# Sixteen more matmuls of zeros on TensorE, between the first and the second projection of an eight-core attention kernel

## The chip, the cores and the metric

The kernel runs on all eight cores of one Trainium2 chip, in two dies of four cores (cores 0 to 3 and 4 to 7). No core talks to another: each takes one of the two batch elements and 4 of the 16 heads. The time is device microseconds of the slowest core, the median over runs. Each core has TensorE (PE), VectorE (DVE), ScalarE (ACT), GpSimd (POOL) and a queue for transfers (SP). The engines run their own instruction lists in order and meet through semaphores.

## The reference, cut to what matters

```python
x = L0_attn_x                               # (2, 1024, 256)
xn = _layernorm(x, axis=-1)
x = x + _L0_attn_ref(xn, Wq, Wkv_down, Wk_up, Wv_up) + _L0_ffn_ref(xn, weight)

# _L0_attn_ref: 16 heads of 16
q = x @ Wq
c_kv = x @ Wkv_down
k = c_kv @ Wk_up
v = c_kv @ Wv_up
# rotate 12 of the 16 dims of q and k by position, then
scores = einsum('bhqd,bhkd->bhqk', qf, kf) * scale      # causal
out = einsum('bhqk,bhkd->bhqd', softmax(scores), v)

# _L0_ffn_ref: blocks of 128 of x and weight go through fp8 e4m3 and back
out = x_deq @ w_deq.T
```

## The kernel before, in words

A core holds 1024 rows of x as 8 tiles of 128 rows, in 4 chunks of two tiles (chunk c holds tiles 2c and 2c+1). The order of the work on every engine is written out by hand in the strings `PE_STEPS`, `ACT_STEPS`, `DVE_STEPS` and `POOL_STEPS` (L100 to L129); a step's name is followed by its numbers, so `A.1` is the projection of chunk 1 and `xn.5` normalizes tile 5. The steps that matter here:

- `warm.n` on PE (L668): n matmuls of a zeroed 128x128 against a zeroed 128x512 in bf16, into PSUM bank 7, which nobody reads at that time. `warm.n.k` first waits for the k-th load of x. The kernel before issues 27 of them. The memset of `zeros_bf` (L517) is all that they need.
- `fold` (L672): the two key and value weight matrices are multiplied into `wfold`, once.
- `stats`, `aggr`, `root` (on ACT), `recip`, `square`, `cube`, `rstd` and `xn` on DVE: layer norm. `xn.i` is L551.
- `xt.c` on PE (L684): four f32 transposes of the normalized chunk c; they wait for both of the chunk's `xn`. The result is copied out of PSUM by ACT (L454) for chunks 0, 1 and 3 and by DVE (L574) for chunk 2.
- `A.c` on PE (L695): the projection of chunk c to q, k and v, eight PE records of f32 matmuls; it waits for the copy of `xt.c`.
- `prod.c` on DVE (L566, L567, L569): the products of the rotation; it waits for `A.c`. Behind it `sum.c` (L304), `rest.c` (L308) and `last.c` (L313) on POOL or DVE build q and k in three bf16 parts, `dup.c` (L464) and `val.c` (L458, values to SBUF) are on ACT, and `val.c` waits for `prod.c`.
- `turn.c.t` on PE (L712): 24 bf16 transposes of queries or keys of chunk c, copied out by ACT (L468) or DVE (L585); it waits for `dup.c` and `last.c`.
- `s.i.u` on PE (L729 where there is a diagonal, L738): score blocks of tile i for the row maximum, which DVE takes (L593). Units 0, 1 and 2 of these wait for `val.0`, `val.1` and `val.2`, whose PSUM banks they take over.
- Later: `t` (L760, scores again, transposed), their exponential on ACT, `pv` (L782), and the quantized product (`xdt`, `ffn`).

On DVE the order around the change is `xn.4`, `xn.5`, `amax.1`, `xn.6`, `xt.2` (the copy), `amax.2`, `xn.7`, `prod.1`, `amax.3`, three `scale` (L637), three `qinv` (L642), `prod.2`, `last.1`, then three score blocks, `max.0`, `low.0`, `sum.2`, `prod.3`. On PE it is `A.0`, `xt.1`, `xt.2`, `A.1`, `turn.0.0`, `turn.0.1`, `A.2`, `s.1.1`, `s.1.0`, `s.0.0`, `xt.3`, `turn.1.0`, `turn.1.1`, `A.3`.

Of the kernel before, what the change touches and what calls it, by code (L numbers as in the profile page):

```python
# [95 lines left out]
def chunk_tiles(c):  # L96
# [1 line left out]


PE_STEPS = """  # L100
    warm.9 fold warm.6 warm.8.1 xt.0 warm.2 warm.2 A.0 xt.1 xt.2 A.1 turn.0.0 turn.0.1 A.2 s.1.1 s.1.0 s.0.0 xt.3
    turn.1.0 turn.1.1 A.3 s.2.2 s.2.0 shift.0 s.3.3 s.3.2 t.0.0.2 t.0.0.0 t.0.1.0 s.3.0 s.3.1 turn.2.0 s.2.1 turn.2.1
    xdt.0 s.5.2 s.4.0 shift.1 s.5.1 pv.0.0 s.5.4 t.1.2.2 t.1.0.0 t.1.2.0 s.4.1 s.4.2 t.1.0.2 s.5.0 pv.0.1 t.1.1.0
    s.5.5 s.4.4 pv.1.0 s.4.3 t.1.3.0 t.1.3.2 s.5.3 ot.0 turn.3.0 pv.1.1 turn.3.1 pv.1.2 wt s.6.2 s.6.5 s.6.0 shift.2
# [774 lines left out]
```

How the kernel before makes its waits and increments, by code:

```python
        def misc_free(eng, e):  # L266
            if misc_at[e]:
                eng.wait_ge(misc_drained, misc_at[e])
# [1 line left out]
        def misc_full(eng, e):  # L270
            eng.wait_ge(misc_filled, misc_at[e] + 1)
# [1 line left out]
        def misc_done(eng, e):  # L273
            eng.wait_ge(misc_drained, misc_at[e] + 1)
# [4 lines left out]
        def tbank_free(eng, e):  # L279
            n = len(T_BANKS)
            if tbank_at[e] >= n:
                eng.wait_ge(t_drained[tbank_at[e] % n], tbank_at[e] // n)
# [1 line left out]
        def tbank_full(eng, e):  # L284
            eng.wait_ge(t_filled, tbank_at[e] + 1)
# [1 line left out]
        def tbank_done(eng, e):  # L287
            n = len(T_BANKS)
            eng.wait_ge(t_drained[tbank_at[e] % n], tbank_at[e] // n + 1)
# [11 lines left out]
        def join_sines(eng, tensor_tensor, c):  # L301
            eng.wait_ge(products_ready, c + 1)
            turning = split[:, c, :, 0, NOPE:HEAD_DIM]
            tensor_tensor(turning, turning, by_sin[:, c, :, :], ALU.add).then_inc(rot_ready[c], 1)
# [1 line left out]
        def split_rest(eng, tensor_tensor, c):  # L306
            eng.wait_ge(rot_ready[c], 1)
            tensor_tensor(split[:, c, :, 2, :], split[:, c, :, 0, :],
                          split[:, c, :, 0, :].bitcast(BF16)[:, :, 1::2], ALU.subtract).then_inc(rest_ready[c], 1)
# [1 line left out]
        def split_last(eng, tensor_tensor, c):  # L311
            eng.wait_ge(rest_ready[c], 1)
            tensor_tensor(split[:, c, :, 3, :], split[:, c, :, 2, :],
                          split[:, c, :, 2, :].bitcast(BF16)[:, :, 1::2], ALU.subtract).then_inc(last_ready[c], 1)
```

## Time and profile before

| | |
|---|---|
| median of 3 runs | 71.74 us (71.73 to 75.72) |
| profiled execution | 71.29 us, span of its slowest core 69.5 us |
| spans of the eight cores | 68.7 to 69.5 us |
| PE busy | 59.1 us (85%), 749 records |
| DVE busy | 50.1 us (72%) |
| ACT, POOL busy | 38.7 us, 35.7 us |
| on the chain that ended last | PE 68%, DVE 25% |

The profile was taken on core 1. Times in a timeline are counted from that core's first instruction. A busy time is the share of the span in which the engine had an instruction in flight. Successive records of one engine overlap by some tens of nanoseconds, on PE by more, so that the start of the next record tells what a group costs, rather than the end of the last. "PEclk" and "granted clock" are the share of full speed at which TensorE's clock ran, 1.00 for 2.4 GHz and 0.50 for 1.2 GHz.

### The profile page before, as it was taken

The page shows a single profiled execution, that of the slowest core. Times are in us where ns is not written, and L with a number is a line of the kernel's source. Part 1 is how long each engine was busy: PE and PEld are TensorE (multiplying, and loading weights), DVE is VectorE, ACT ScalarE, POOL GpSimd, SP SyncE. Part 2 cuts the span into 40 slices and gives each one's busy share as a digit, 9 for nine tenths or more (in the row PEclk, how much of TensorE's full clock was granted, in tenths as well). Part 3 has the DMA queues.
Part 4 walks back from the last instruction along what each step waited for, and adds up shares of the span by engine and source line. Part 5 has one row for each costly group of instructions (what it writes and reads, how often), then busy time and mean ns, then how long its engine had stood idle before and what let it go on. Part 6 is the DMA issues. An engine that isn't in the chain of part 4 may idle for free.

```text
span 69.5 us, 1987 instructions; the slowest of 8 cores (68.7 to 69.5 us)
## 1 busy us (share of the span) xinstructions
PE 59.1 (85%) x749; PEld 36.6 (53%) x749; DVE 50.1 (72%) x145; ACT 38.7 (56%) x81; POOL 35.7 (51%) x57
## 2 busy tenths in 40 slices
PE   2999999123999799898699997999999998999920
PEld 1326467022979488474255572675544466676500
DVE  2051899899999697999999999999992622202740
ACT  0802017186207237896249963699945888896310
POOL 5400005844905987699498957995301100267820
PEclk9999999999569999999999999999999999999996
DMA  0789510000000000000000000000001000000040
GB/s 0 212 106 301 183 38 0 0 5 0 0 0 9 0 0 0 0 0 9 0 0 0 0 9 0 0 9 0 9 0 38 0 0 9 0 0 9 0 94 19
DMA packets 2425, 1.84 MB, mean 27 GB/s; under 512 B 1512, under 2 KB 2024, under 8 KB 2408
## 3 DMA queue, kind: packets, MB, share of 16 engines
q1 hardware_dynamic: 2064, 1.56, 9.0%
q10 hardware_dynamic: 352, 0.16, 0.8%
q8 instruction: 6, 0.10, 0.6%
q14 instruction: 3, 0.02, 0.1%
HBM read 1.46 MB, written 0.26 MB: 25 GB/s over the span
## 4 chain that ended last, share of the span: by engine, by line
PE 68%; DVE 25%; issue 2%; ACT 1%
PE ps L782 13%; DVE block_max L593 12%; PE ps L668 12%; PE ps L760 10%; PE ps L695 10%; PE ps L738 7%; PE ps L712 3%; PE ps L684 3%; DVE xn L551 3%; PE ps L821 2%; PE ps L729 2%; PE ps L791 2%; DVE qk L585 2%; PE ps L672 2%; PE ps L808 2%
## 5 line engine op out<-in xcount | busy, mean ns | idle before, releaser
L593 DVE TENSOR_REDUCE block_max<-ps 128x1 f32<-128x512 f32 (+2 forms) x36 | 22.6, 684 | 0.5 <-PE ps L738 0.3
L495 ACT ACTIVATE probs<-ps 128x512 f32<-128x512 f32 x36 | 19.5, 598 | 4.4 <-PE ps L760 3.7
L738 PE MATMUL ps<-qk 96*128 96x512 bf16 (+2 forms) x56 | 12.5, 304 | 0.8 <-DVE qk L585 0.8
L782 PE MATMUL ps<-probs,v_sb 128*17 128x128 f32 (+1 forms) x216 | 12.7, 313 | 0.0
L760 PE MATMUL ps<-qk 104*128 104x128 bf16 (+1 forms) x108 | 11.8, 237 | 0.2 <-ACT qk L483 0.2
L381 POOL TENSOR_SCALAR_AFFINE_SELECT probs<-probs 128x512 f32<-128x512 f32 x8 | 5.0, 634 | 9.6 <-ACT probs L495 9.6
L760 PEld LDWEIGHTS ps<-qk 104*128 104x128 bf16 x108 | 7.7, 97 | 4.3 <-issue 2.7
L668 PE MATMUL ps<-zeros_bf 128*128 128x512 bf16 x27 | 8.4, 472 | 1.2 <-DVE zeros_bf L517 1.2
L389 POOL TENSOR_TENSOR scaled<-xn,qinv 128x512 f32<-128x512 f32 x4 | 4.2, 1041 | 7.9 <-DVE qinv L642 7.7
L695 PE MATMUL ps<-wfold,xt_sb 128*128 128x192 f32 x32 | 7.4, 383 | 0.0
L397 POOL TENSOR_TENSOR summed<-scaled,raised 128x512 f32<-128x512 f32 (+1 forms) x5 | 5.8, 1156 | 2.4 <-DVE raised L320 2.3
L695 PEld LDWEIGHTS ps<-wfold,xt_sb 128*128 128x128 f32 x32 | 6.3, 225 | 0.6 <-issue 0.4
L738 PEld LDWEIGHTS ps<-qk 96*128 96x128 bf16 x56 | 4.9, 97 | 3.2 <-DVE block_max L593 1.4
L684 PE MATMUL ps<-ident,xn 128*128 128x128 f32 x16 | 3.0, 316 | 3.9 <-DVE xn L551 3.9
L653 DVE TENSOR_TENSOR ffn_sb<-ps,unit_scale 128x256 f32<-128x256 f32 x4 | 1.7, 422 | 6.3 <-PE ps L821 6.3
L412 POOL TENSOR_TENSOR quantized<-summed,raised 128x512 bf16<-128x512 f32 x4 | 5.1, 1273 | 1.9 <-PE ps L808 1.9
L668 PEld LDWEIGHTS ps<-zeros_bf 128*128 128x128 bf16 x27 | 2.9, 115 | 5.2 <-issue 2.4
L782 PEld LDWEIGHTS ps<-probs,v_sb 128*17 128x17 f32 x216 | 4.1, 96 | 2.6 <-issue 1.1
L468 ACT COPY qk<-ps 96x512 f32<-96x512 f32 x6 | 3.3, 583 | 3.7 <-PE ps L712 3.7
L524 DVE BATCH_NORM_STATS2 stats<-xs 128x6 f32<-128x256 f32 x8 | 3.3, 412 | 2.8 <-DMA xs<-x 2.8
L729 PE MATMUL ps<-late_keys,ident_bf 128*128 128x128 bf16 (+2 forms) x16 | 4.4, 277 | 0.7 <-ACT v_sb L458 0.5
L551 DVE TENSOR_SCALAR xn<-xs,moments,rstd 128x256 f32<-128x256 f32 x8 | 4.7, 594 | 0.0
(78 smaller groups left out, 83.2 us busy)
## 6 DMA issues: line engine op xcount, KB each, us to landing
xs<-x SPq DMA_DIRECT2D x3, 256.0 KB, 5.8
xs<-x SPq DMA_DIRECT2D x2, 128.0 KB, 3.2
out<-out_sb SPq DMA_DIRECT2D x3, 64.0 KB, 1.7
table_sb<-table SPq DMA_DIRECT2D x1, 112.0 KB, 5.8
wkdv_sb<-wkdv ACTq DMA_DIRECT2D x1, 96.0 KB, 3.3
wfold<-wq ACTq DMA_DIRECT2D x1, 64.0 KB, 5.7
w_sb<-wffn SPq DMA_DIRECT2D x1, 64.0 KB, 5.5
qk<-ones SPq DMA_DIRECT2D x1, 64.0 KB
```

Source lines behind the costliest of these rows:

```text
L397: nc.gpsimd.tensor_tensor(work_of(summed, c), work_of(scaled, c), work_of(raised, c), ALU.add)\
L412: nc.gpsimd.tensor_tensor(work_of(quantized, c), work_of(summed, c), work_of(raised, c), ALU.subtract).then_inc(rounded, 1)
L495: tbank_inc(nc.scalar.activation(probs[:, k % PR, h:h + heads, 0:n * P], ps[:, tbank(e), :].rearrange("p (h n) -> p h n", h=heads), ACT.Ex ...
L551: nc.vector.tensor_scalar(xn[:, i, :], xs[:, i, :], moments[:, i, 0:1], rstd[:, i:i + 1], ALU.subtract, ALU.mult).then_inc(xn_ready, 1)
L593: nc.vector.tensor_reduce(block_max[:, i, h:h + heads, max_slot(unit)], ps[:, b, :].rearrange("p (h n) -> p h n", h=heads), axis=AX.X, op= ...
L668: nc.tensor.matmul(ps[:, M_BANK, :], zeros_bf[:, 0:P], zeros_bf[:, :], start=True, stop=True)
L684: ins = nc.tensor.transpose(ps[:, tbank(e), (a * CT + t) * P:(a * CT + t + 1) * P], xn[:, c * CT + t, a * P:(a + 1) * P], ident[:, :])
L695: ins = nc.tensor.matmul(projection(c)[:, t, :], xt_sb[:, c, a, t * P:(t + 1) * P], wfold[:, a, :], start=(a == 0), stop=(a == EH - 1))
L729: nc.tensor.matmul(to, ident_bf[:, :], late_keys[:, :].unsqueeze(1).to_broadcast([P, heads, P]), start=True, stop=False, skip_group_check= ...
L738: ins = nc.tensor.matmul(to, qk[0:SPLIT_ROWS, 0, i // CT, h0 + k, q0:q0 + P], keys, start=not has_diagonal, stop=True, skip_group_check=True)
L760: ins = nc.tensor.matmul(ps[:, tbank(e), k * n * P:(k + 1) * n * P], qk[:, 1, j // CT, h0 + k, j % CT * P:(j % CT + 1) * P], qk[:, 0, i // ...
L782: ins = nc.tensor.matmul(ps[32 * h:32 * h + VC, O_BANK, at:at + n * P], v_sb[:, j, h, :], probs[:, k % PR, h, 0:n * P], start=(q == 0), st ...
```

## The change

Two steps are added to the string that orders TensorE: `warm.11` behind `A.0` and `warm.5` between `xt.1` and `xt.2`. Neither waits for anything. No other string, tile, buffer or wait is changed.

```diff
--- before.py
+++ after.py
@@ -98,7 +98,7 @@
 PE_STEPS = """
-    warm.9 fold warm.6 warm.8.1 xt.0 warm.2 warm.2 A.0 xt.1 xt.2 A.1 turn.0.0 turn.0.1 A.2 s.1.1 s.1.0 s.0.0 xt.3
+    warm.9 fold warm.6 warm.8.1 xt.0 warm.2 warm.2 A.0 warm.11 xt.1 warm.5 xt.2 A.1 turn.0.0 turn.0.1 A.2 s.1.1 s.1.0 s.0.0 xt.3
```

On TensorE, behind the first projection (`A.0`, the first L695 row here), the instruction list differs in this piece; a row is a run of equal instructions, L684 are the transposes `xt`, L668 the zeros, L712 `turn.0`:

```order
 L668 MATMUL ps<-zeros_bf 128x512 x4
 L695 MATMUL ps<-wfold,xt_sb 128x192 x4
-L684 MATMUL ps<-ident,xn 128x128 x8
+L668 MATMUL ps<-zeros_bf 128x512 x11
+L684 MATMUL ps<-ident,xn 128x128 x4
+L668 MATMUL ps<-zeros_bf 128x512 x5
+L684 MATMUL ps<-ident,xn 128x128 x4
 L695 MATMUL ps<-wfold,xt_sb 128x192 x4
 L712 MATMUL ps<-ident_bf,split 32x128 x48
```

The eight transposes, which stood together, now have five matmuls of zeros between their halves and eleven ahead of them; the lists of DVE, ACT, POOL and SP are the same in both.

## Rows read from the trace of the kernel before

**Rows 1.** Cores: us from first to last instruction, mean granted TensorE clock.

```profile
core 0: 69.5 us, clock 0.951
core 1: 69.5 us, clock 0.966
core 5: 68.8 us, clock 0.964
```

**Rows 2.** The chain that ended last, core 1: start us, us, what.

```profile
17.00 1.11 PE ps L684 x4
18.11 2.52 PE ps L695 x8
20.63 1.00 PE ps L712 x48
21.63 1.51 PE ps L695 x8
...
23.16 0.04 DVE split L566
```

**Rows 3.** PE windows of one us, core 1: us, busy (x), PEclk, DMA share, GB/s.

```profile
16.00:17.00 1.00, 0.00 (x1) 1.00 0.00 0
17.00:18.00 1.00, 1.00 (x5) 0.52 0.00 0
20.00:21.00 1.00, 1.00 (x27) 0.78 0.00 0
```

**Rows 4.** The same, core 0.

```profile
14.00:15.00 1.00, 0.66 (x4) 0.94 0.04 8
21.00:22.00 1.00, 1.00 (x18) 0.65 0.00 0
```

**Rows 5.** PE timeline, core 1: start, us, engine, line, operation, count, [idle before].

```profile
1.24 4.02 PE L668 MATMUL ps<-zeros_bf 128*128 128x512 bf16 x9 [1.24 <-DVE zeros_bf L517]
...
9.58 0.60 PE L684 MATMUL ps<-ident,xn 128*128 128x128 f32 x4
10.02 1.03 PE L668 MATMUL ps<-zeros_bf 128*128 128x512 bf16 x4
10.95 1.54 PE L695 MATMUL ps<-wfold,xt_sb 128*128 128x192 f32 x8
15.22 0.65 PE L684 MATMUL ps<-ident,xn 128*128 128x128 f32 x4 [2.73 <-DVE xn L551]
17.00 1.11 PE L684 MATMUL ps<-ident,xn 128*128 128x128 f32 x4 [1.12 <-DVE xn L551]
17.91 2.72 PE L695 MATMUL ps<-wfold,xt_sb 128*128 128x192 f32 x8
20.55 1.07 PE L712 MATMUL ps<-ident_bf,split 128*32 128x128 bf16 x48
21.56 1.57 PE L695 MATMUL ps<-wfold,xt_sb 128*128 128x192 f32 x8
...
24.27 0.39 PE L729 MATMUL ps<-late_keys,ident_bf 128*128 128x512 bf16 x1 [0.48 <-ACT v_sb L458]
```

**Rows 6.** DVE timeline, core 1.

```profile
20.27 0.40 DVE L551 TENSOR_SCALAR xn<-xs,moments,rstd 128x256 f32<-128x256 f32 x1
20.66 0.42 DVE L566 TENSOR_TENSOR split<-ps,table_sb 128x256 f32<-128x256 f32 x1
...
22.32 0.31 DVE L642 RECIPROCAL qinv<-unit_scale 128x4 f32<-128x4 f32 x3
23.16 0.42 DVE L566 TENSOR_TENSOR split<-ps,table_sb 128x256 f32<-128x256 f32 x1 [0.53 <-PE ps L695]
...
27.87 0.42 DVE L566 TENSOR_TENSOR split<-ps,table_sb 128x256 f32<-128x256 f32 x1 [0.40 <-PE ps L695]
```

**Rows 7.** PE and DVE timelines, core 0.

```profile
19.63 1.90 PE L712 MATMUL ps<-ident_bf,split 128*32 128x128 bf16 x48
23.17 0.42 DVE L566 TENSOR_TENSOR split<-ps,table_sb 128x256 f32<-128x256 f32 x1 [1.46 <-PE ps L695]
27.87 0.42 DVE L566 TENSOR_TENSOR split<-ps,table_sb 128x256 f32<-128x256 f32 x1 [0.79 <-PE ps L695]
```

**Rows 8.** DVE timeline, core 5.

```profile
22.48 0.42 DVE L566 TENSOR_TENSOR split<-ps,table_sb 128x256 f32<-128x256 f32 x1 [0.37 <-PE ps L695]
27.18 0.42 DVE L566 TENSOR_TENSOR split<-ps,table_sb 128x256 f32<-128x256 f32 x1 [1.13 <-PE ps L695]
```

## The prediction

> **What bounds the kernel now.** I read the cores first. Core 0 and core 1 both span 69.5 us, though core 0 had a lower mean clock [rows 1]; that says that the clock matters somewhere, and where is the first question. The chain that ended last on core 1 runs on DVE up to 17.00 us (the layer norm that `xt.2` waits for) and from there on PE: four transposes, `A.1`, `turn.0` and `A.2` take 1.11, 2.52, 1.00 and 1.51 us, and then DVE's `prod.2` starts at 23.16 [rows 2]. In this piece PE is what is waited for.
>
> The windows tell why it takes so long. Core 1's clock stands at 1.00 up to 17.00, falls there to 0.50, and is back within 20 to 21 us [rows 3]. What PE did before the fall: nothing from 12.49 (10.95 + 1.54) to 15.22, four transposes of 0.65, and again nothing for 1.12 us [rows 5]. On core 0 the same two stretches lie about a microsecond earlier, its clock falls just before 15 us, and it comes back only within 21 to 22 [rows 4]. The same work at the two levels, core 1 [rows 5]: the projection 2.72 (`A.1`) against 1.54 and 1.57 (`A.0`, `A.2`), four transposes 1.11 against 0.60 and 0.65; the 48 of `turn.0` 1.90 on core 0 against 1.07 on core 1 [rows 5, 7].
>
> The second question is what of this PE time the end sees. DVE waits 0.53 us before `prod.2` on core 1, 1.46 on core 0 and 0.37 on core 5 [rows 6 to 8]. From `prod.2` to `prod.3` it is 4.71 us on core 1, 4.70 on core 0 and 4.70 on core 5, and from `prod.3` to the end of the span 41.6 us on all three (69.5 - 27.87 twice, 68.8 - 27.18) [rows 1, 6 to 8]. So behind `prod.2` nothing gives way: the end of a core is the start of its `prod.2` plus 46.3 us. The whole forecast is where `prod.2` will start.
>
> **The change part by part.**
>
> *Eleven zeros behind `A.0`.* Four of them held PE from 10.02 to 10.95, 0.23 us each, at full clock [rows 5]. Eleven take 2.56 us. Put behind the end of `A.0` at 12.49, they end at 15.05, and `xt.1` starts at 15.22 when its input comes: 0.17 us to spare, rather more since PE records overlap. Cost nothing, covered by the idle 2.73 us. If the clock were low there, one would cost 4.02 / 9 = 0.45 us [rows 5] and eleven 4.9, 2.2 over the gap. The clock is at 1.00 in all of this stretch, so I take 0.23.
>
> *Five zeros between `xt.1` and `xt.2`.* `xt.1` holds PE 0.44 us (from `xt.0` at 9.58 to the next at 10.02), so they start at 15.66, take 5 x 0.23 = 1.16, and end at 16.82, ahead of `xt.2` at 17.00 by 0.18. Cost nothing if the clock is up. On core 0, where it fell before its second stretch, they would cost 2.2 and run over; that is a rival below. Their LDWEIGHTS run beside the matmuls, within the 0.23. Nobody waits for the zeros, and they write a bank that no one reads until the first `shift`.
>
> *The clock from 17.00 on.* With 16 zeros the two stretches leave PE idle for about 0.2 and 0.2 us instead of 2.73 and 1.12. That zeros keep the clock up is what the start shows: nine took 0.45 each, only zeros and `fold` followed, and from 10.02 on they take 0.23 [rows 5]. So I take full clock from 17.00: `xt.2` 0.44, `A.1` 1.54, `turn.0` 1.07, `A.2` 1.57, all together 4.62, and `A.2` ends at 21.62 at the latest, 1.5 us earlier than the 23.13 of now.
>
> *What of it DVE can take.* This is the cap. DVE runs `prod.1` at 20.66, 0.39 us after `xn.7` began and with no wait shown [rows 6]; at most 0.07 of that is the late end of `A.1` (on less disturbed cores the step is about 0.32). Everything ahead of it on DVE is bound by DVE alone. Behind it come `amax.3` and six small ones, the last of which ends at 22.63 [rows 6]. So `prod.2` cannot start before 22.63 - 0.07 = 22.56, while PE will be ready at 21.62: PE gets a microsecond in hand that nobody uses. Of the 1.5 us that PE gains, **0.60 us** (23.16 - 22.56) reach `prod.2` on core 1. Bounds: 0.53, DVE's idle time alone, and 0.67 if successive records overlap by another 0.07.
>
> *What is late next.* After `prod.2` the path to `prod.3` goes over `val.2` on ACT, which `s.0.0` waits for [rows 5], and then PE without a gap. All of it hangs on `prod.2` and moves with it. `s.1.0` now has to wait for `val.1`, which ACT reaches only after POOL's part of chunk 1; that is about 22.7, still ahead of `val.2`. DVE then has 0.40 us of idle before `prod.3` [rows 6], which can take up a collision of `last.1` with POOL. So I carry 0.60 to the end.
>
> *Sum over cores.* Core 1: 69.5 - 0.60 = 68.9. Core 0 has waited 1.46 and gains that and more, 68.0; core 5 gains 0.37, 68.4. Core 1 stays the slowest. Profiled execution: 71.29 - 0.60 = **70.69**. The median of the runs is 71.74, 0.45 above it. The clocks of the cores fall at other moments on each core, so the slowest core of a run without a profile may be a late one (as core 1) with a long low stretch (as core 0); such a core would give up between 0.60 and 1.6 us (1.46 and the late `prod.1`). If all of the 0.45 is that, the time after is again about 70.7; if none is, 71.14. I take **70.9**.
>
> **The rivals.**
>
> *R1, nothing reaches the end.* The 0.60 us is eaten by what DVE meets when its instructions move against POOL's, or the slowest core was bound by something that the profiled one does not show. For it: 0.6 us is small, and a DVE instruction that meets POOL's can cost that. Against it: three cores with different waits have the same 46.3 us behind `prod.2`. Time 71.3 to 71.8.
>
> *R2, the low clock costs the median more than the profile shows.* The slowest core of most runs is a late one that stays low as long as core 0 did; it gets 1.6 us back: 71.74 - 1.6 = 70.1, faster by over 2%. For it: the 0.45 us between profile and median. Against: two runs agree at 71.73 and 71.74.
>
> *R3, the zeros don't hold the clock.* Then it falls where it does now. On core 0, before 15 us, the five zeros come at 0.45, 2.2 us from about 14.8 on, to 17.0, against `xt.2` at 16.03 now: core 0 is 1.0 us later, 70.5 in span, 72.3 in the profiled execution. Against it: the kernel's own start.
>
> *R4, the hole only moves, slower.* PE, now early, has a new idle stretch behind `A.2`: it ends about 21.6, `s.1.1` takes about 0.4, `s.1.0` waits to 22.7, `s.0.0` to 24.27 - 0.60 = 23.67. That is about 1.4 us idle in 2.1. If the clock falls on this, `xt.3`, `turn.1` and `A.3` run at the low level, +0.46 (1.11 - 0.65), +0.83 (1.90 - 1.07) and +1.15 (2.72 - 1.57), all on the path to `prod.3`: +2.4, and net of 0.60 it is +1.8: 73.1 in the profiled execution, 73.5 against the median. It decides for slower as soon as the clock is low for `turn.1` and `A.3` both. For it: less work in the stretch that now is full. Against: on core 1 the clock held through 2.73 idle plus four transposes and fell only in the second gap [rows 3, 5]; and the work just ahead of the new gap is dense.
>
> The Trainium skill (TensorE: Matmul & The Clock Gate, Part 4: PE-mode transpose) says that transposes do not count as busy for the clock in the same way and do not reach the full level. By that rule `turn.0`, in the middle of the dense piece, would be a gap too, and R4 would come true. The trace agrees only in part: the 48 transposes do run at both levels, 1.90 and 1.07 us [rows 5, 7], and whether they count in holding it no row here shows.
>
> **How the numbers follow.** Forecast (0.5 to 1.1 us gained, 70.6 to 71.2): 0.66. R1: 0.16. R2: 0.08. R3: 0.04, inside 2%. R4: 0.06. A measurement of this kernel can tell about 2% (1.4 us) from no change; so faster is R2, 0.08; slower is R4, 0.06; the rest, 0.86, is within 2%. The forecast's own range is 70.6 to 71.2. To hold 8 in 10 it has to take in R1 and part of R2: 70.3 to 71.9.
>
> **What would show it.** In the profile after: granted clock 1.00 on every core from 12 to 24 us; L668 eleven in about 2.6 us and five in 1.2; `xt.1` and `xt.2` starting as soon after their `xn` as now; L695 near 1.55 and L684 near 0.6 for all chunks; `A.2` ending near 21.6 on a core as late as core 1, and DVE without idle time before `prod.2`; a gap on PE instead, before `s.1.0` and `s.0.0`; span minus `prod.2` still 46.3. The forecast is wrong if `prod.2` starts later than 22.7 on such a core, if the clock falls anywhere before 30 us, or if the 46.3 us do not hold.

## The result and the profile after

The changed kernel takes 71.07 us, the median of five runs (71.05 to 72.73), against 71.73 us for the kernel before on the same chip. The ratio is 0.9923, with a 95% interval from 0.9901 to 0.9946: 0.8% faster, or 0.55 us by the ratio and 0.66 by the medians, which is clear of noise and below 2%. The prediction was 70.9 us, between 70.3 and 71.9. The profiled execution took 71.07 us, where 70.69 was forecast, with a span of 69.3 on its slowest core. That is now core 4; the rows below are from it unless they say otherwise. (The 72.73 us, and 75.72 us of the kernel before, are disturbed runs, which the ratio leaves out.)

The cores of the profiled execution, to be held against [rows 1]:

```profile
core 0: 68.5 us, clock 0.994
core 3: 68.9 us, clock 0.997
core 4: 69.3 us, clock 0.994
```

No core's mean clock is below 0.99 any more; they were 0.949 to 0.967. In windows of one microsecond the granted clock is 1.00 on all eight cores from 10 to 32 us, where [rows 3, 4] had 0.50. Three of these windows, core 4:

```profile
14.00:15.00 1.00, 0.95 (x4) 1.00 0.00 0
17.00:18.00 1.00, 0.96 (x8) 1.00 0.00 0
20.00:21.00 1.00, 1.00 (x9) 1.00 0.00 0
```

PE's timeline on core 4, for [rows 5]:

```profile
12.41 2.54 PE L668 MATMUL ps<-zeros_bf 128*128 128x512 bf16 x10
15.32 0.66 PE L684 MATMUL ps<-ident,xn 128*128 128x128 f32 x4 [0.36 <-DVE xn L551]
15.81 1.24 PE L668 MATMUL ps<-zeros_bf 128*128 128x512 bf16 x5
17.09 0.66 PE L684 MATMUL ps<-ident,xn 128*128 128x128 f32 x4
17.58 1.47 PE L695 MATMUL ps<-wfold,xt_sb 128*128 128x192 f32 x8
...
18.98 1.07 PE L712 MATMUL ps<-ident_bf,split 128*32 128x128 bf16 x48
...
19.98 1.57 PE L695 MATMUL ps<-wfold,xt_sb 128*128 128x192 f32 x8
...
22.74 0.28 PE L729 MATMUL ps<-late_keys,ident_bf 128*128 128x256 bf16 x1 [0.86 <-ACT v_sb L458]
...
24.07 0.39 PE L729 MATMUL ps<-late_keys,ident_bf 128*128 128x512 bf16 x1 [0.82 <-ACT v_sb L458]
```

The zeros fill the two stretches and delay nothing: from `xt.0` to `xt.1` it is 5.65 us on core 4 and was 5.64 on core 1 (15.22 - 9.58), and from `xt.1` to `xt.2` it is 1.77 and was 1.78 (17.00 - 15.22). (One record of the eleven is missing in this trace.) `A.1` takes 1.47 in place of 2.72, and `A.2` ends at 21.55. PE is then idle in a new place, twice, waiting for `val.1` and `val.2` of ACT. DVE on core 4 and on core 3, for [rows 6]; the first piece is core 4:

```profile
22.04 0.76 DVE L637 TENSOR_SCALAR unit_scale<-amax 128x4 f32<-128x4 f32 x3
22.71 0.36 DVE L642 RECIPROCAL qinv<-unit_scale 128x4 f32<-128x4 f32 x3
22.99 0.39 DVE L566 TENSOR_TENSOR split<-ps,table_sb 128x256 f32<-128x256 f32 x1
...
27.66 0.42 DVE L566 TENSOR_TENSOR split<-ps,table_sb 128x256 f32<-128x256 f32 x1 [1.13 <-PE ps L695]
```

Core 3:

```profile
22.11 0.31 DVE L637 TENSOR_SCALAR unit_scale<-amax 128x4 f32<-128x4 f32 x3
22.38 0.31 DVE L642 RECIPROCAL qinv<-unit_scale 128x4 f32<-128x4 f32 x3
22.61 0.40 DVE L566 TENSOR_TENSOR split<-ps,table_sb 128x256 f32<-128x256 f32 x1
```

`prod.2` (L566) has no wait ahead of it any more on any core: it starts when DVE comes to it. But DVE comes to it 5.46 us after `xt.2` on core 3 (22.61 - 17.15), and 5.90 on core 4. The difference is nearly all in one group, the three `scale`, 0.31 against 0.76 us. What they meet is GpSimd's `rest.1` (L308), first core 4, then core 3:

```profile
22.16 0.61 POOL L308 TENSOR_TENSOR split<-split 128x256 f32<-128x256 f32 x1
...
22.23 0.65 POOL L308 TENSOR_TENSOR split<-split 128x256 f32<-128x256 f32 x1
```

The three `scale` of core 4 begin at 22.04 and last to 22.80; two of them take 0.16 and 0.17 us and one takes 0.61, which ends only when GpSimd's 0.61 us are over. On core 3 none takes longer than 0.17, and the same GpSimd instruction took 0.65 in place of 0.61. In both cases `rest.1` begins 0.12 us after the first `scale`; why it is DVE that waits on one core and not on the other, these rows do not show. In the profile of the kernel before, the three `scale` took 0.31 us on all eight cores.

A useful measure from here on is the time from the start of `xt.1`, which comes when the core's input and its layer norm are done, to the end of the core's span. It takes out that cores get their input at different times (in this execution 13.90 to 15.38 us). Before, it was 54.3 us on cores 1 and 3, 55.24 on core 0, 55.08 on core 7 and 53.96 to 54.05 on the rest. After, it is 53.5 on six cores and 54.0 on cores 1 and 4, those with the long `scale`.

### The profile page after: what moved, and what is told of

It is laid out like the page before. It is cut to its first block, busy times and chain, and to the rows that moved or that the text cites. A ratio compares the mean times of both kernels' runs of the same rounds, so it can differ in the third digit from the quotient of the medians.

```text
span 69.3 us, 2018 instructions; the slowest of 8 cores (67.9 to 69.3 us)
## 1 busy us (share of the span) xinstructions
PE 61.1 (88%) x764; PEld 36.5 (53%) x765; DVE 49.6 (72%) x145; ACT 38.8 (56%) x81; POOL 36.1 (52%) x57
## 4 chain that ended last, share of the span: by engine, by line
PE 60%; DVE 34%; issue 1%; ACT 1%
PE ps L782 13%; DVE block_max L593 12%; PE ps L668 12%; PE ps L760 10%; PE ps L738 7%; DVE xn L551 5%; PE ps L695 4%; DVE amax L632 3%; DVE split L566 2%; PE ps L821 2%; PE ps L729 2%; DVE qk L585 2%; PE ps L791 2%; PE ps L672 2%; PE ps L808 2%
## 5 line engine op out<-in xcount | busy, mean ns | idle before, releaser
L668 PE MATMUL ps<-zeros_bf 128*128 128x512 bf16 x42 | 12.3, 441 | 1.3 <-DVE zeros_bf L517 1.2
L668 PEld LDWEIGHTS ps<-zeros_bf 128*128 128x128 bf16 x43 | 4.5, 109 | 6.8 <-issue 2.6
L695 PE MATMUL ps<-wfold,xt_sb 128*128 128x192 f32 x32 | 6.1, 335 | 0.0
L695 PEld LDWEIGHTS ps<-wfold,xt_sb 128*128 128x128 f32 x32 | 5.1, 190 | 0.6 <-issue 0.4
L712 PE MATMUL ps<-ident_bf,split 128*32 128x128 bf16 x192 | 4.6, 220 | 0.0
```

The source lines that it names most:

```text
L668: nc.tensor.matmul(ps[:, M_BANK, :], zeros_bf[:, 0:P], zeros_bf[:, :], start=True, stop=True)
L695: ins = nc.tensor.matmul(projection(c)[:, t, :], xt_sb[:, c, a, t * P:(t + 1) * P], wfold[:, a, :], start=(a == 0), stop=(a == EH - 1))
```

## The experiments

All ratios are against the kernel before, on the same chip, with their 95% intervals.

### Only the eleven, only the five

```diff
-warm.2 A.0 warm.11 xt.1 warm.5 xt.2 A.1
+warm.2 A.0 warm.11 xt.1 xt.2 A.1
```

> Only the eleven matmuls of zeros behind the first projection; the 1.12 us gap between the transposes of chunks 1 and 2 stays empty. Theory A (the clock fell because of the two stretches taken together, and filling the longer is enough): granted clock 1.00 through 12 to 24 us, prod.2 on DVE 5.46 to 5.90 us after xt.2 as in the changed kernel, time 71.1 us. Theory B (the second gap is what tips the clock): low on some cores from about 17 us, DVE waits for PE before prod.2 again, 71.5 to 71.8 us.

Measured: 70.92 us, ratio 0.9875 (0.9842 to 0.9908). The clock is 1.00 on all cores from 12 to 24 us, and from `xt.1` to the end it is 53.5 us on six cores and 53.9 on two. Theory A holds: with the long stretch filled, the clock outlasts the gap of 1.1 us. Core by core this is what the changed kernel has (53.5 and 54.0), so the five zeros add nothing to the eleven. That the ratio is below 0.9923 does not make this kernel the faster one: the changed kernel itself had 0.989 when it ran again on another chip (below).

```diff
-warm.2 A.0 warm.11 xt.1 warm.5 xt.2 A.1
+warm.2 A.0 xt.1 warm.5 xt.2 A.1
```

> Only the five matmuls of zeros ahead of xt.2; the 2.73 us stretch behind the first projection stays empty. Theory A: on cores whose clock fell before 15 us in the kernel before, it falls again, the five zeros then run at 0.45 us each, 2.2 us in place of a gap of 1.1, and xt.2 starts about 1 us late there; cores whose clock fell later keep it. The slowest core decides: 71.5 to 72.7 us, no gain. Theory B: the clock is kept on all cores and the time is that of the changed kernel, 71.1 us.

Measured: 70.77 us, ratio 0.9888 (0.9863 to 0.9914). The mechanism of theory A is there, and its time is wrong. Three cores (2, 3 and 6) kept the clock. On the other five it fell between 14 and 16 us. Windows of core 1:

```profile
14.00:15.00 1.00, 0.89 (x5) 0.79 0.00 0
15.00:16.00 1.00, 1.00 (x4) 0.50 0.00 0
16.00:17.00 1.00, 1.00 (x5) 0.50 0.00 0
17.00:18.00 1.00, 1.00 (x6) 0.51 0.00 0
18.00:19.00 1.00, 1.00 (x8) 1.00 0.00 0
```

And its PE timeline:

```profile
14.11 0.72 PE L684 MATMUL ps<-ident,xn 128*128 128x128 f32 x4 [2.73 <-DVE xn L551]
14.62 2.34 PE L668 MATMUL ps<-zeros_bf 128*128 128x512 bf16 x5
16.76 1.06 PE L684 MATMUL ps<-ident,xn 128*128 128x128 f32 x4
17.61 1.65 PE L695 MATMUL ps<-wfold,xt_sb 128*128 128x192 f32 x8
```

The five zeros take 2.34 us at the low clock and `xt.2` comes 0.87 us late (2.65 behind `xt.1` in place of 1.78), near the microsecond that was expected. But the clock is back at 18 us, during `A.1`, which takes 1.65. In the kernel before, core 0 had it back only past 21. This core ends 54.0 us after its `xt.1`, where core 7 of before, whose `xt.1` also came near 14 us, took 55.08. So zeros that come too late to keep the clock still bring it back sooner, and that is worth more than the delay that they cause. The core with the latest input and the longest span of this execution (core 2, `xt.1` at 15.27 us, span 68.8) was one of the three that kept it; core 4, which lost it, was at 68.7.

### Less filler

```diff
-warm.2 A.0 warm.11 xt.1 warm.5 xt.2 A.1
+warm.2 A.0 warm.6 xt.1 xt.2 A.1
```

> The kernel before with only six matmuls of zeros behind the first projection, 1.3 us of work in the stretch of 2.73, and the second gap empty. If less filler is enough to hold the clock: 1.00 from 12 to 24 us on all cores and 70.9 us as with eleven. If not: it falls on some cores near 17 us as in the kernel before, those cores have prod.2 6.0 us or more behind xt.2 instead of 5.46, and the slowest of them gives 71.2 to 71.7 us.

Measured: 71.41 us (70.73 to 71.84), ratio 0.9939 (0.9891 to 0.9986). The two longest of the six executions, 71.81 and 71.84 us, ended on cores with a mean clock of 0.951: with six zeros an execution can still come out as long as the kernel before (71.67 on this chip), and the two medians stand at 0.996. Three cores kept the clock, five lost it near 16 us. The cores of the profiled execution:

```profile
core 1: 69.1 us, clock 0.965
core 3: 68.4 us, clock 1.000
core 5: 69.3 us, clock 0.966
```

On core 1 PE was idle for 1.44 us, did four transposes, and was idle for 1.11: it lost the clock, and `prod.2` came 6.04 us after `xt.2`. On core 3 the same two gaps, 1.44 and 1.11, did not lose it. The same instructions at the two levels, core 1:

```profile
17.70 2.58 PE L695 MATMUL ps<-wfold,xt_sb 128*128 128x192 f32 x8
...
22.83 0.42 DVE L566 TENSOR_TENSOR split<-ps,table_sb 128x256 f32<-128x256 f32 x1 [0.49 <-PE ps L695]
```

Core 3:

```profile
16.73 1.47 PE L695 MATMUL ps<-wfold,xt_sb 128*128 128x192 f32 x8
...
22.14 0.40 DVE L566 TENSOR_TENSOR split<-ps,table_sb 128x256 f32<-128x256 f32 x1
```

All five cores that lost the clock wait 0.30 to 0.54 us for PE ahead of `prod.2`; none of the three that kept it waits. From `xt.1` to the end it is 53.9 to 54.2 us on the five and 53.5 on core 0; cores 3 and 4 kept the clock and still have 53.9, for there the three `scale` took 0.76 us. With six, then, it depends on the core and the execution whether the clock holds; with eleven, it held on every core of all eight profiles.

### More filler than the gap holds

```diff
-warm.11 xt.1 warm.5 xt.2 A.1
+warm.11 xt.1 warm.9 xt.2 A.1
```

> Nine instead of five matmuls of zeros ahead of xt.2, 0.86 us more than the gap holds, so xt.2 and the second projection come about 0.8 us later at full clock. Theory (DVE caps the gain, PE is 1.1 us ahead of prod.2): A.2 ends about 0.3 us before DVE is ready, nothing changes, 71.1 us. Rival (PE is what prod.2 waits for, as before the change): prod.2 0.8 us later, 71.9 us.

Measured: 70.61 us, ratio 0.9873 (0.9842 to 0.9904). On core 6, the slowest, `xt.2` came at 17.71, 2.43 us after `xt.1` and so 0.66 late, and `prod.2` came 7.24 after `xt.1` (22.52 - 15.28), where core 3 of the changed kernel has 7.23. Nothing was lost.

```diff
-warm.11 xt.1 warm.5 xt.2 A.1
+warm.11 xt.1 warm.15 xt.2 A.1
```

> Fifteen instead of five matmuls of zeros ahead of xt.2, 2.15 us more than the gap holds, all at full clock. Theory (PE has 1.1 us in hand ahead of prod.2, and no more): xt.2 about 2.1 us late against the changed kernel, prod.2 1.0 us later (6.5 us behind xn.5 instead of 5.5), 71.7 to 72.1 us, as slow as the kernel before. Rival (PE's place does not matter here): 70.9 us.

Measured: 71.67 us, ratio 1.0 (0.9982 to 1.0018). The clock is up all the time, and the whole gain is gone. PE and DVE on core 1:

```profile
15.86 3.40 PE L668 MATMUL ps<-zeros_bf 128*128 128x512 bf16 x15
19.09 0.60 PE L684 MATMUL ps<-ident,xn 128*128 128x128 f32 x4
```

```profile
23.54 0.42 DVE L566 TENSOR_TENSOR split<-ps,table_sb 128x256 f32<-128x256 f32 x1 [0.32 <-PE ps L695]
```

`xt.2` is 1.96 us late, and `prod.2` starts 8.18 us after `xt.1`, 0.95 later than undisturbed; DVE waits for PE again. The two runs bracket what PE has in hand: 0.66 us cost nothing, 1.96 cost 0.95, so it is about a microsecond. Core 5 of this run had the long `scale` (0.76), and its `prod.2` came 8.22 us after `xt.1` against 8.17 or 8.18 on the others: where DVE has to wait for PE anyway, the meeting costs next to nothing.

### Using the microsecond: DVE's order

```diff
 DVE: -xn.7 prod.1 amax.3 scale.3 scale.2 scale.1 qinv.2 qinv.1 qinv.3 prod.2 last.1
 DVE: +xn.7 prod.1 prod.2 amax.3 last.1 scale.3 scale.2 scale.1 qinv.2 qinv.1 qinv.3
 ACT: -turn.0.1 dup.1 val.1 val.2
 ACT: +turn.0.1 val.1 dup.1 val.2
```

> The changed kernel with DVE's prod.2 moved ahead of amax.3, the three scale and the three qinv, and ScalarE's val.1 ahead of dup.1, so that the microsecond PE has in hand is used. Theory (DVE's order, not PE, starts prod.2): prod.2 starts about 21.6 on a core with xt.2 at 17.1 instead of 22.6 to 23.0, prod.3 about 1 us earlier, limited by DVE's 1.0 us of idle time before it; 70.0 to 70.3 us. Rival (GpSimd's row of work from 21.5 to 28 us then is late for chunk 2): 70.6 to 71.1 us.

Measured: 70.71 us, ratio 0.9875 (0.9853 to 0.9898), not told apart from the changed kernel as it ran again below (0.989). From `xt.1` to the end it is 53.4 to 53.5 us on all eight cores: the `scale` are short on all of them, and no more than that is gained. `prod.2` does start a microsecond earlier, but `prod.3` does not follow. DVE on core 4, the slowest:

```profile
21.50 0.42 DVE L566 TENSOR_TENSOR split<-ps,table_sb 128x256 f32<-128x256 f32 x1 [0.17 <-PE ps L695]
...
26.01 1.20 DVE L304 TENSOR_TENSOR split<-split,by_sin 128x192 f32<-128x192 f32 x1
27.13 0.41 DVE L566 TENSOR_TENSOR split<-ps,table_sb 128x256 f32<-128x256 f32 x1
```

`sum.2` (L304) took 1.20 us, where it took 0.35 on core 4 of the changed kernel. It began at 26.01, and GpSimd had begun its `vq.1` at 25.95:

```profile
25.95 1.05 POOL L389 TENSOR_TENSOR scaled<-xn,qinv 128x512 f32<-128x512 f32 x1
```

The rival of this run, that GpSimd takes it back, had the right size (70.6 to 71.1) but not the mechanism: GpSimd was not late, it stood in DVE's way.

The same order without any zeros:

> The kernel before, without any added zeros, with DVE's prod.2 moved ahead of amax.3, scale and qinv, and val.1 ahead of dup.1. Theory (before the change PE at the low clock is what prod.2 waits for): prod.2 still starts when A.2 ends, about 6.1 us after xt.2 on a core whose clock fell at 17 us, 7.1 where it fell before 15; the time is that of the kernel before, 71.4 to 71.7 us. Rival (DVE's order was the bound all along and the clock is a bystander): as the same order with the zeros, 70.7 us.

Measured: 71.81 us, ratio 1.002 (1.0003 to 1.0037). The order by itself gives nothing. The execution that was profiled took 108.93 us and is not read here; another one was profiled:

> A profile of the new order without zeros. Theory: the clock falls as in the kernel before, DVE waits about 1.5 us or more for PE ahead of prod.2 (it stands in front of amax.3, scale and qinv now), prod.2 5.9 to 7.1 us behind xt.2, and these instructions come later instead. Rival: prod.2 under 5 us behind xt.2.

Measured: 71.71 us in a single run, and on core 4 of its profile:

```profile
23.22 0.42 DVE L566 TENSOR_TENSOR split<-ps,table_sb 128x256 f32<-128x256 f32 x1 [1.75 <-PE ps L695]
```

DVE stands 1.75 us in front of `prod.2`, which comes 6.13 us after `xt.2`, and the clock is low from 17 to 21 us on this core. Without the clock the order has nothing to use.

### Moving DVE's instructions away from GpSimd's

The changed kernel ran once more beside the next one, with the same text and no edit:

> The changed kernel itself on the same chip as the next one: ratio to the kernel before 0.987 to 0.993; from xt.1 to the end of a core 53.5 us, or 53.9 to 54.0 on a core where the three scale on DVE meet GpSimd's rest.1.

Measured: 70.81 us, ratio 0.989 (0.9863 to 0.9918). From `xt.1` to the end 53.5 us on five cores and 53.9 to 54.0 on cores 0, 3 and 5. Core 5 was the slowest, at 69.1 us.

```diff
 DVE, against the order above:
-prod.2 amax.3 last.1 scale.3 ... qinv.3 s.1.1 s.1.0 s.0.0 max.0 low.0 sum.2 prod.3
+prod.2 amax.3 last.1 sum.2 scale.3 ... qinv.3 s.1.1 s.1.0 s.0.0 max.0 low.0 prod.3
```

> The changed kernel with prod.2 ahead of amax.3, val.1 ahead of dup.1, and DVE's sum.2 moved from behind low.0 to behind last.1, so that it no longer meets GpSimd's vq.1 (in the kernel with the first two alone sum.2 took 1.20 us instead of 0.35). Theory (that meeting took back what the new order had given): prod.3 0.7 us earlier, from xt.1 to the end of a core 52.7 to 53.1 us instead of 53.5, 70.0 us. Rival (another meeting of DVE and GpSimd takes its place): 53.4 us, 70.7 us.

Measured: 70.49 us, ratio 0.9849 (0.9823 to 0.9875); 53.3 us from `xt.1` to the end. The rival is right for the most part. `sum.2` is short again, and now the three `scale` meet GpSimd's `add.w`, core 3:

```profile
23.43 0.34 DVE L304 TENSOR_TENSOR split<-split,by_sin 128x192 f32<-128x192 f32 x1
23.70 0.84 DVE L637 TENSOR_SCALAR unit_scale<-amax 128x4 f32<-128x4 f32 x3
...
23.76 0.76 POOL L397 TENSOR_TENSOR summed<-scaled,raised 64x256 f32<-64x256 f32 x1
```

```diff
-prod.1 prod.2 amax.3 last.1 sum.2 scale.3 scale.2 scale.1 qinv.2 qinv.1 qinv.3
+prod.1 scale.2 scale.1 prod.2 amax.3 scale.3 last.1 sum.2 qinv.2 qinv.1 qinv.3
```

> As the kernel with sum.2 behind last.1, and scale.2 and scale.1 moved ahead of prod.2 and scale.3 ahead of last.1, away from GpSimd's additions (they had taken 0.84 us there instead of 0.31). Theory (what is left between the second and the fourth projection is DVE's meetings with GpSimd): prod.3 0.5 us earlier, from xt.1 to the end of a core 52.7 to 52.9 us instead of 53.3, 69.9 to 70.1 us. Rival (once more the meeting moves to the next instruction): 53.2 us, 70.4 us.

Measured: 70.01 us (70.00 to 70.12), ratio 0.977 (0.9755 to 0.9786). From `xt.1` to the end it is 52.85 us on core 3 (68.2 - 15.35). DVE there:

```profile
21.38 0.22 DVE L637 TENSOR_SCALAR unit_scale<-amax 128x4 f32<-128x4 f32 x2
21.62 0.42 DVE L566 TENSOR_TENSOR split<-ps,table_sb 128x256 f32<-128x256 f32 x1
...
23.00 0.20 DVE L637 TENSOR_SCALAR unit_scale<-amax 128x4 f32<-128x4 f32 x1
23.11 0.41 DVE L313 TENSOR_TENSOR split<-split 128x256 f32<-128x256 f32 x1
23.45 0.35 DVE L304 TENSOR_TENSOR split<-split,by_sin 128x192 f32<-128x192 f32 x1
...
26.38 0.42 DVE L566 TENSOR_TENSOR split<-ps,table_sb 128x256 f32<-128x256 f32 x1 [0.16 <-PE ps L695]
```

All are at their short durations, and `prod.3` starts 11.03 us after `xt.1`, against 11.91 on core 3 of the changed kernel and 12.65 on core 1 of the kernel before. This version beats both: 2.3% faster than before.

## Why the prediction was right, and where it was off

*What bounds.* Right. The end of a core is the start of its `prod.2` plus 46.3 us in the kernel after too: 69.3 - 22.99 on core 4, 68.9 - 22.61 on core 3. From `prod.3` on it stays at 41.5 to 41.7 on every core of every profile that was read but the last version's, where it is 41.8 to 41.9.

*Eleven and five zeros, cost nothing.* Right, and with more room than was reckoned: 0.36 us ahead of `xt.1`, not 0.17.

*The clock.* Right on all eight cores. That it is the clock that gives the gain, and not something else about the order on PE, is shown by the run with six zeros: with one and the same instruction list the five cores that lost the clock took 2.4 to 2.65 us for `A.1` and had the old distance from `xt.2` to `prod.2` (5.84 to 6.11), with DVE waiting for PE, and the three that kept it took 1.47, without a wait. The new order of DVE without any zeros gave nothing (1.002), and the fifteen kept the clock and lost the gain because they hold up `xt.2`.

*A.2 ends at 21.62.* It ended 4.46 us after `xt.2` (21.55 - 17.09); the forecast was 4.62, as an upper bound.

*The cap by DVE.* Right as a mechanism: the runs with nine and fifteen zeros show the microsecond that PE has in hand. Its size was off by core. The term was 5.56 us from `xt.2` to `prod.2`; measured are 5.45 or 5.46 on six cores and 5.90 on two. So a core like core 1 of before (6.16) gains 0.70, or only 0.26, both outside the bounds that were given, 0.53 and 0.67. One of the signs that were named for a wrong forecast came: on core 4, as late as core 1 was, `prod.2` starts at 22.99, later than 22.7. What was overlooked is in the step "what of it DVE can take": it took DVE's idle 0.53 us as pure gain and the DVE instructions ahead of `prod.2` at the times that they had before. With the idle time goes the cover for a meeting of the three `scale` with GpSimd's `rest.1`: it costs 0.44 us, which 0.53 us of waiting would have hidden, as the 0.32 us in the run with fifteen zeros nearly did. Now it shows at the end on the cores on which it happens. (In the profile of the kernel before it happened on none, so there the gap hid nothing yet.) In both profiles of the changed kernel the slowest core is one of these. R1 was therefore partly true: something of DVE and GpSimd ate part of the 0.6, though the forecast put the possible meeting at `last.1`, behind `prod.2`. There the change did away with one: `last.1` took 0.76 to 0.97 us on six cores before and takes 0.41 or 0.42 on all eight now.

*What is late next.* `val.1` and `val.2` are what PE waits for, as said, and `s.1.0` started at 22.74, as said (22.7).

*From the profiled execution to the median.* The median came out nearer (70.9 against 71.07) than the step that it rests on: the profiled execution was to fall by 0.60, from 71.29 to 70.69, and fell by 0.22, to 71.07, while the median fell by 0.66 (0.55 by the ratio). So its nearness is in part luck: the meeting on DVE was left out, and the low clock cost the usual execution of the kernel before more than its profile shows, and the two pull opposite ways. The forecast went below 71.14 on the guess that a late core that is long at the low clock sets the median, and the spans and clocks of all executions bear that guess out: of 42 executions of the kernel before that were run beside the experiments (one of 76.43 us is left aside), 34 ended on a core with a mean clock of 0.951, core 0's, with spans up to 70.0 us. The profiled one, with 69.5, was among the shorter. But such a core does not hand its whole gain to the end, and so R2 did not come. By core 0's 55.24 us, a core with a span of 69.9 had its `xt.1` at about 14.7 us (an estimate); the latest `xt.1` in the profiles is 15.4, and with 53.5 to 54.0 us behind it that core ends at 68.9 to 69.4. Once the clock holds, the core with the latest input ends last, and the time falls by 0.5 to 1.0 us, not 1.6.

*R3*, the clock not held, did not come. Its price can be judged by the run with five zeros alone, and it was wrong in sign: the delay of `xt.2` was near what was said (0.87 us), but the zeros restored the clock sooner, and such a core ended earlier than in the kernel before.

*R4*, the clock falling in the new gaps, did not come either. (On core 1 of before it fell at the end of the second gap and not within it: the window from 16 to 17 us still has 1.00 [rows 3].) Behind `A.2` PE has gaps of 0.86 and 0.82 us on core 4, with one pair of score blocks between them, and the clock stayed at 1.00. That `turn.0`'s transposes lie in the middle did no harm; whether they count as work for the clock stays open, since the projections on both sides may have been enough.

## What to carry to other kernels

Filler on an idle engine can pay when the profile shows the clock low in work that is waited for; read off, however, not what the engine gains (1.5 us here) but where the next engine's own order stops the gain (0.3 to 0.8 us here), and move that engine's work in the same edit. Idle time in front of a wait is not free of charge to remove: look at what it covered, such as two engines meeting. To compare executions in which the input arrives at different times on each core, measure from the first event that hangs on the input to the end, core by core.

## What the runs showed of the hardware that was not expected

- Some DVE instructions are held up by GpSimd's elementwise ones until these are over. Three `scale` of 128x4 took 0.31 us on most cores and 0.76 and 0.84 when they met a GpSimd addition or subtraction of 0.6 to 0.8; `sum.2` took 0.35 and 1.20. `amax.3`, a reduction, stayed at 0.67 or 0.68 beside GpSimd's `sum.1` and `rest.1`. The Trainium skill (GPSIMD Engine Reference, 1. Specifications) says that the two engines share their SBUF interfaces, and that DVE instructions with two SBUF inputs or in a mode with two ports contend with GpSimd. The trace agrees in the two-input case (`sum.2`, 1.20 against 0.35); that the `scale` belongs to the other case no row here shows by itself, only that it is held.
- Which of the two pays changes from core to core, and no row here shows what decides it: with the same order and distances equal to 0.01 us, `scale` was long on 2 of 8 cores in one profile of the changed kernel and on 3 of 8 in the other.
- Matmuls of zeros keep the clock up (1.00 on all cores in eight profiles with eleven of them), and at the low level they bring it back sooner: five of them took 2.34 us, and the clock was back at 18 us, during the next projection, where core 0 of the kernel before had it back past 21.
- The same two gaps on PE, 1.44 and 1.11 us around four transposes, lost the clock on core 1 and not on core 3 of one execution.
